# A recurrence and a binarised FFN on eight cores: work of VectorE moved to GpSimd and TensorE, and cut into narrower pieces

## The chip, the cores and the metric

One Trainium2 chip, eight cores, one program on all of them, with no exchange between cores. The metric is the device time of the slowest core in microseconds. The kernel before took 3438.3 us (median of 3 runs, 3436.58 to 3439.08).

## What is computed

For each of four sequences x of 8192 rows and 1024 columns (cut from the reference):

```python
xn = layernorm(x)                               # per row
Bx = xn @ W_B.T + b_B
h[t] = tanh(A * h[t-1] + Bx[t])                 # 8192 steps, one after the other
s = h @ W_C.T + b_C
bw1, bw2 = alpha1 * sign(w1), alpha2 * sign(w2) # alpha: mean |w| of a row
g = silu(gelu(xn @ bw1.T + b1) @ bw2.T + b2)
y = x + s * g
```

## The kernel before, in words

Two cores share a sequence. The recurrence needs all earlier rows, so each core runs 8192 steps of it: the first 4096 over the first half of its sequence (for the odd core the real state, for the even core masked away by a table `amtab`), the next 4096 over its own half, for which it also computes the FFN and the output. All other work is dealt out between the steps.

**A step.** The 1024 columns of h lie as 8 columns on 128 partitions, in three chains of 3, 3 and 2 columns. A step is three scans on VectorE (L772: u = A*h + Bx, as a scan over pairs) and three tanh on ScalarE (L900: u to h). The scan of chain w at step t waits for tanh t-1 of that chain, the tanh for the scan. h lies in PSUM (tile `pk`), A and Bx in SBUF (`d`, a ring of 512 rows). From step 4096 to 4224 both inputs of a scan lie in SBUF (`atab` and `d`).

**The plan.** Every engine walks through the same loop over t from 0 to 8191, and tables made ahead of time say which further instruction it issues behind the step's own (`*_AT`, `*_STEP`). `place(free, start, n)` takes the first n free steps from `start`; `DVE_FREE` gives VectorE at most one further instruction in a step, as a rule, and `ACT_FREE` the same for ScalarE. 5737 of the steps carry such an instruction on VectorE. Each engine, and each DMA queue with it, works in order: an instruction that waits holds all behind it.

**The further work, by stage.** (1) Layernorm tile n (64 tiles of 128 rows, 32 of the first half for Bx, 32 of the own half for the FFN; one per 64 steps): SP loads `xq`; VectorE takes 8 statistics of 128 columns (L606) and one aggregate (L611); GpSimd makes rsq = (var+eps)^-0.5 in two instructions of one column (L592, L596; the second is a power); VectorE normalises in 16 pieces of 64 columns (L619; 8 of 128 for the tiles below 4); TensorE transposes (L965), and VectorE copies to `xsT` or `xmT` in 4 pieces of 256 bf16 columns (L639). (2) Bx: TensorE (L1052 to L1055), evicted by ScalarE (L928). (3) Steps 24 to about 1000: 32 chunks of the weights: ScalarE takes the sign (L910), VectorE the absolute value in 8 pieces of 256 (L806), TensorE sums the absolute values to alpha (L1066, L1069); steps 1024 to 1028 copy alpha to `al1`, `al2` (L814, L816). (4) From step FS = 1053 a chunk of 128 hidden units every G = 13 steps: TensorE F1 (L1083, 8 matmuls of 256 columns), VectorE times alpha (L787) and plus b1 (L798), two pieces of 128 columns each, ScalarE gelu (L944). (5) F2 (L1100) over 32 chunks into `acc`, every 104 steps (`p_base(h)`); then VectorE z1 = acc*alpha (L688), z2 = z1+b2 (L694), ScalarE tanh(z/2) (L953), VectorE q = (tanh+1)*z (L701), in 4 pieces of 128 columns each, and q goes to DRAM. (6) From step 4224 every 64 steps: VectorE copies h out (L659, pieces of 24 to 132 columns), TensorE multiplies by W_C into `wc_ps` (L986, L989), VectorE takes 0.5*s*q (L669) and adds x (L676), 4 pieces of 128 each, SP stores y.

Of the kernel before, what the change touches and what calls it, by code (L numbers as in the profile page):

```python
# [13 lines left out]
D = 1024  # L14
# [17 lines left out]
W2N = 8  # L32
G = 13
# [99 lines left out]
def place_ln(n):  # L133
    st = place(DVE_FREE, LN_BASE[n], 9)
    nm = place(DVE_FREE, st[8] + 5, n_norm(n))
    ev = place(DVE_FREE, nm[-1] + (12 if n < 4 else 9), 4)
    LN_LAST[n] = nm[-1]
    for i, t in list(enumerate(st)) + list(enumerate(nm, 11)) + list(enumerate(ev, 31)):
        LN_AT[t] = (n, i)
        LN_STEP[n, i] = t  # L140
# [6 lines left out]
B0_STEP = LN_STEP[1, 34] + 2  # L147
# [3 lines left out]
ABS_STEP = {}  # L151
for _c in range(HC):
    _s = max(SIGN_STEP[16 * _c + 15] + 2, ABS_STEP[8 * _c - 1] + 1 if _c else 0)
    for _p, _t in enumerate(place(DVE_FREE, _s, 8, 2)):
        ABS_STEP[8 * _c + _p] = _t
AL_STEP = {_c: ABS_STEP[8 * _c + 7] + 2 for _c in range(HC)}

ALV_STEPS = place(DVE_FREE, AL_STEP[HC - 1] + 24, 5)
FS = ALV_STEPS[4] + 19

BC_AT = {_t: _n for _n, _t in enumerate(place(DVE_FREE, 300, 16, 2))}
FS += -FS % G
assert LN_STEP[NPREP - 1, 34] < FS
# [16 lines left out]
ZM_AT, ZA_AT, GL_AT = {}, {}, {}  # L180
for _g in range(NI * HC):
    for _f in range(2):
        ZM_AT[FS + G * _g + 6 * _f] = (_g, _f)
        ZA_AT[FS + G * _g + 6 * _f + 1] = (_g, _f)
        GL_AT[FS + G * _g + 6 * _f + 3] = (_g, _f)
for _t in list(ZM_AT) + list(ZA_AT):
    assert DVE_FREE[_t]
    DVE_FREE[_t] = False
# [39 lines left out]
EV = ("z1", "z2", "q")  # L228
EV_STEP = {}
TH_STEP = {}  # L230
for _h in range(NPS):
    _s = p_base(_h) + 67
    for _n in range(8):
        EV_STEP[_h, _n] = _s = place(DVE_FREE, _s, 1)[0]
# [3 lines left out]
    for _n, _t in enumerate(place(DVE_FREE, _s + 2, 4)):  # L238
        EV_STEP[_h, 8 + _n] = _t
for _h in range(NPS - 1):  # L240
    assert EV_STEP[_h, 11] < TH_STEP[_h + 1, 0]
for _n in range(NPREP, NLN):
    place_ln(_n)
for _n in range(1, NLN - 1):
    assert LN_STEP[_n, 34] < LN_LAST[_n + 1] and LN_LAST[_n] < LN_STEP[_n + 1, 8]
for _b in range(1, NB // 2):
    assert LN_STEP[LN_OF["s", 2 * _b + 1], 34] < bx_step(_b, 0) + 1

CLR_STEP = place(DVE_FREE, LN_STEP[NLN - 1, 34] + 1, 1)[0]
# [33 lines left out]
for _t, _k, _x in _ev:  # L283
# [18 lines left out]
def build_nc():  # L302
# [10 lines left out]
    b2_d = nc.dram_tensor("b2", [128, D], F32, kind="ExternalInput").ap()  # L313
# [5 lines left out]
    xnt_d = nc.dram_tensor("xnt_d", [NI, 128, DC * 256], BF16, kind="Internal").ap()  # L319
    q_d = nc.dram_tensor("q_d", [HALF, D], F32, kind="Internal").ap()  # L320

    with ExitStack() as ctx:
# [24 lines left out]
        mvq = sb("mvq", 2)  # L347
        veq = sb("veq", 1)
        rsq = sb("rsq", 1)
        cneg = sb("cneg", 1)  # L350
        onesd = sb("onesd", 1)
# [13 lines left out]
        b2_sb = sb("b2_sb", D)  # L365
# [46 lines left out]
        al1_ps = pk[1].ap()[:, 0:HC]  # L412

# [35 lines left out]
        s_f1, s_zm, s_zp, s_gl, s_f2 = sm("s_f1"), sm("s_zm"), sm("s_zp"), sm("s_gl"), sm("s_f2")  # L449
        s_z1, s_z2, s_th, s_q = sm("s_z1"), sm("s_z2"), sm("s_th"), sm("s_q")  # L450
# [9 lines left out]
        def _(sync):  # L460
# [11 lines left out]
            sync.dma_start(out=b2_sb, in_=b2_d).then_inc(s_c[9], 16)  # L472
            for t in range(T):
# [15 lines left out]
                if t in XM_ST:  # L489
                    n = XM_ST[t]  # L490
                    i = LN_TILES[n][1] // 2
                    sync.wait_ge(s_eq, 4 * (n + 1))
                    sync.dma_start(out=xnt_d[i, :, :], in_=xmT).then_inc(s_xst, 16)
                if t in XF_AT:
# [4 lines left out]
                    sync.dma_start(out=xfT[i % 2], in_=xnt_d[i, :, :]).then_inc(s_xf[i % 2], 16)  # L499
                if t == FS - 32:  # L500
# [54 lines left out]
            for n, (c0, c1) in enumerate(((0, 512), (512, 768), (768, 1024))):  # L555
                sync.wait_ge(s_o, 8 * j + c1 // 256)
# [7 lines left out]
        def _(gpsimd):  # L564
# [603 lines left out]
```

## Time and profile before

| | us |
|---|---|
| median of 3 runs | 3438.3 |
| the profiled execution | 3437.29 |
| its span, first to last instruction, slowest core (6) | 3435.7 |
| spans of the other cores | 3414.1 to 3435.5 |
| VectorE busy, 30366 instructions | 3167.1 (92%) |
| ScalarE busy, 27145 instructions | 2723.4 (79%) |
| TensorE busy, 10280 matmuls | 2135.0 (62%) |
| GpSimd busy, 149 instructions | 56.6 (2%) |

The span is 1.6 us below the execution's own time. "Busy" is the time in which at least one instruction of the engine runs, so three scans that overlap count once. Mean times of instructions contain their latency and can be added up only where they do not overlap. A row of the timeline merges equal instructions that follow on one another: its first number is the start, its second the time to the end of the last.

### The profile page before, as it was taken

To read this page: it belongs to the slowest core of one execution; us is meant where nothing else is said; L and a number is where in the kernel's file an instruction comes from. 1 tells how busy PE (TensorE), PEld (TensorE's weight loads), DVE (VectorE), ACT (ScalarE), POOL (GpSimd) and SP (SyncE) were. 2 spreads that over 40 slices of the span, in tenths; PEclk is the share of its full clock that TensorE was granted. 3 is DMA by queue.
4 is the path that set the end of the run, shared out by engine and by line. 5 is a ranking of instruction groups with operands and counts; after the bars stand their busy time and mean duration, and the time that the engine had idled before them with its cause. 6 is when DMAs were issued, how large, how long until landed. Compare 5 with 4: busy or idle time off the path is not lost.

```text
span 3435.7 us, 88589 instructions; the slowest of 8 cores (3414.1 to 3435.7 us)
## 1 busy us (share of the span) xinstructions
PE 2135.0 (62%) x10280; PEld 1146.5 (33%) x10280; DVE 3167.1 (92%) x30366; ACT 2723.4 (79%) x27145; POOL 56.6 (2%) x149
## 2 busy tenths in 40 slices
PE   4676754566556665566666676666766666666652
PEld 3444432333333333333333333333333333333210
DVE  8999989999999999999998898998999989998888
ACT  7888877777777777778887787777787877787776
POOL 0000000000000000000000000000000000000000
PEclk7666655777777778777878887888788888887775
DMA  5444422666566666566656775666666656656551
GB/s 182 151 156 158 143 83 88 174 177 189 172 179 182 183 179 187 175 190 174 179 173 181 194 191 174 200 182 202 184 187 205 199 182 203 187 183 198 146 166 49
DMA packets 429931, 591.54 MB, mean 172 GB/s; under 512 B 48016, under 2 KB 310416, under 8 KB 425238
## 3 DMA queue, kind: packets, MB, share of 16 engines
q1 hardware_dynamic: 427968, 583.74, 56.6%
q14 instruction: 502, 4.11, 0.5%
q0 software_dynamic: 1216, 2.11, 0.4%
q8 instruction: 95, 1.56, 0.2%
q10 hardware_dynamic: 150, 0.02, 0.0%
HBM read 529.05 MB, written 58.72 MB: 171 GB/s over the span
## 4 chain that ended last, share of the span: by engine, by line
DVE 65%; ACT 20%; PE 6%; DMA 5%; issue 3%; SPq 1%; DVEq 0%; ACTq 0%
DVE pk L772 38%; ACT pk L900 14%; DVE xnq L619 6%; DVE pk L787 5%; DVE pk L798 5%; DMA w2r<-s_d 4%; DVE stq L606 3%; ACT d L928 2%; DVE pk L688 1%; PE pk L1100 1%; DVE zb L694 1%; DVE qb L701 1%; PE pk L1055 1%; PE pk L1083 1%; DVE pk L669 1%
## 5 line engine op out<-in xcount | busy, mean ns | idle before, releaser
L900 ACT ACTIVATE pk<-pk 128x3 f32<-128x3 f32 x24189 | 2368.4, 157 | 677.9 <-DVE pk L772 51.5
L772 DVE TENSOR_TENSOR_SCAN pk<-pk,d 128x6 f32<-128x6 f32 x24189 | 2476.1, 163 | 218.6 <-ACT pk L900 6.0
L1083 PE MATMUL pk<-xfT,w1r 128*128 128x256 bf16 x4096 | 701.6, 329 | 780.8 <-ACT h_odd L944 368.5
L1083 PEld LDWEIGHTS pk<-xfT,w1r 128*128 128x128 bf16 x4096 | 442.3, 114 | 1046.3 <-issue 932.0
L1100 PE MATMUL pk<-w2r,h_odd 128*128 128x512 bf16 x1024 | 339.6, 439 | 118.1 <-DMA w2r<-s_d 115.1
L1055 PE MATMUL pk<-xsT,wb_sb 128*128 128x256 bf16 x1984 | 332.0, 324 | 0.0
L619 DVE TENSOR_SCALAR xnq<-xq,mvq,rsq 128x64 bf16<-128x64 f32 (+1 forms) x992 | 300.8, 304 | 1.2 <-POOL rsq L579 1.0
L787 DVE TENSOR_TENSOR pk<-pk,al 128x128 f32<-128x128 f32 x1024 | 292.4, 286 | 0.8 <-PE pk L1083 0.4
L798 DVE TENSOR_TENSOR pk<-pk,b_sb 128x128 f32<-128x128 f32 x1024 | 292.6, 286 | 0.0
L1055 PEld LDWEIGHTS pk<-xsT,wb_sb 128*128 128x128 bf16 x1984 | 204.1, 113 | 86.3 <-issue 24.0
L1100 PE MATMUL pk<-w2r,stage 128*128 128x512 bf16 x512 | 170.0, 421 | 94.4 <-DMA w2r<-s_d 93.7
L1100 PEld LDWEIGHTS pk<-w2r,h_odd 128*128 128x128 bf16 x1024 | 111.6, 109 | 284.8 <-issue 243.2
L928 ACT ACTIVATE d<-pk 128x86 f32<-128x86 f32 x744 | 177.0, 238 | 5.8 <-PE pk L1055 5.8
L1100 PE MATMUL pk<-w2r,raw 128*128 128x512 bf16 x512 | 163.6, 438 | 25.8 <-DMA w2r<-s_d 25.2
L910 ACT ACTIVATE stage<-raw 128x128 bf16<-128x128 f32 x512 | 155.3, 303 | 0.0
L989 PE MATMUL pk<-wc_sb,hsT 128*128 128x512 bf16 x496 | 155.2, 469 | 0.0
L1066 PE MATMUL pk<-onesd,raw 128*128 128x1 f32 x512 | 100.3, 326 | 69.7 <-DVE raw L806 69.7
L606 DVE BATCH_NORM_STATS2 stq<-xq 128x6 f32<-128x128 f32 x512 | 142.5, 279 | 0.7 <-DMA xq<-xp 0.7
L944 ACT ACTIVATE h_odd<-pk 128x128 bf16<-128x128 f32 x512 | 139.7, 273 | 0.0
L965 PE MATMUL pk<-ident,xnq 128*128 128x128 bf16 x512 | 76.8, 268 | 95.1 <-DVE xnq L619 94.8
L1066 PEld LDWEIGHTS pk<-onesd,raw 128*128 128x128 f32 x512 | 101.4, 300 | 87.6 <-issue 87.5
L1100 PEld LDWEIGHTS pk<-w2r,stage 128*128 128x128 bf16 x512 | 53.6, 105 | 189.4 <-issue 172.3
(85 smaller groups left out, 1479.9 us busy)
## 6 DMA issues: line engine op xcount, KB each, us to landing
w2r<-s_d SPq DMA_DIRECT2D x2048, 128.0 KB, 3.9
w1r<-s_d SPq DMA_DIRECT2D x512, 256.0 KB, 4.0
raw<-w SPq DMA_DIRECT2D x32, 1024.0 KB, 5.9
xq<-xp SPq DMA_DIRECT2D x32, 512.0 KB, 4.5
s_d<-stage SPq DMA_DIRECT2D x64, 256.0 KB, 5.4
xq<-xm SPq DMA_DIRECT2D x32, 512.0 KB, 4.3
q_d<-qb SPq DMA_DIRECT2D x64, 256.0 KB, 2.2
raw<-xm SPq DMA_DIRECT2D x32, 512.0 KB, 5.6
```

Of the source, the lines that this page charges most:

```text
L606: i = vector.bn_stats(out=stq[:, 6 * i_:6 * i_ + 6], in_=xq[n % 2][:, 128 * i_:128 * (i_ + 1)])
L619: i = vector.tensor_scalar(out=xnq[:, cs], in0=xq[n % 2][:, cs], scalar1=mvq[:, 0:1], scalar2=rsq, op0=ALU.subtract, op1=ALU.mult)
L772: i = vector.tensor_tensor_scan(out=u_ps(w, bk, t % 8), data0=h_in, data1=d1s[:, sl, 2 * c0:2 * (c0 + n)], initial=0.0, op0=ALU.mult, op1= ...
L787: i = vector.tensor_tensor(out=cs, in0=cs, in1=al1[:, c:c + 1].to_broadcast([128, 128]), op=ALU.mult)
L798: i = vector.tensor_tensor(out=cs, in0=cs, in1=b1_sb[:, c:c + 1].to_broadcast([128, 128]), op=ALU.add)
L900: i = scalar.activation(out=h_out, in_=pairs(u_ps(w, bk, t % 8)), func=AF.Tanh)
L910: i = scalar.activation(out=stage[c % 2][:, 128 * p:128 * (p + 1)], in_=raw[c % 4][:, 128 * p:128 * (p + 1)], func=AF.Sign)
L928: i = scalar.activation(out=d1r[:, l0 + B3[p]:l0 + B3[p + 1], ec, 1], in_=bx_ps[ec % 2][:, B3[p]:B3[p + 1]], func=AF.Copy)
L1055: i = tensor.matmul(out=bx_ps[ec % 2], lhsT=wb_sb[:, D * dc + 128 * ec:D * dc + 128 * (ec + 1)], rhs=xsT[b % 2][:, 256 * dc:256 * (dc + 1) ...
L1066: tensor.matmul(out=al1_ps[:, c:c + 1], lhsT=raw[c % 4][:, 128 * dc:128 * (dc + 1)], rhs=onesd, start=(dc == 0), stop=(dc == DC - 1))
L1083: i = tensor.matmul(out=f1_ps[g % 2], lhsT=w1r[g % 3][:, 128 * dc:128 * (dc + 1)], rhs=xfT[i_ % 2][:, 256 * dc:256 * (dc + 1)], start=(dc ...
L1100: i = tensor.matmul(out=acc, lhsT=hbuf[i_ % 2][k][:, 128 * s:128 * (s + 1)], rhs=w2r[n % W2N], start=(k == 0), stop=(k == HC - 1))
```

## The change

The diff, cut to its core; the semaphore counts that follow from the new number of pieces are left out.

- Normalisation (all tiles but the first): one GpSimd instruction of 1024 columns behind rsq, in place of VectorE's pieces; the transposes of a tile wait for it as a whole. Tile n's aggregate goes to `mvq[n % 2]`. The copies after the transposes become 8 pieces of 128 bf16 columns.
- Absolute values: GpSimd takes |w| = w * sign(w) in two halves of 1024 columns for a chunk.
- b1 and b2 enter the PSUM sums on TensorE as b/alpha, each in three bf16 parts on 3 partitions: one more matmul for each F1 chunk and one ahead of each F2 sum. The quotients are made once, on GpSimd, with a power of -1: 32 columns for b1 at step 1025, twice 512 columns (on 3 partitions) for b2 at step 1034. L798 and L694 go.
- F1 times alpha is three pieces of 86, 85 and 86 columns; F2 times alpha (straight to `zb`) and 0.5*s*q (straight to `yo`) five pieces of 103 or 102.
- (tanh+1)*z is two GpSimd instructions of 512 columns; adding x to the output is one for each 512 columns. The splitting of b_C into three parts also goes to GpSimd (step 300).

```diff
@@ the plan
 def place_ln(n):
     st = place(DVE_FREE, LN_BASE[n], 9)
-    nm = place(DVE_FREE, st[8] + 5, n_norm(n))
-    ev = place(DVE_FREE, nm[-1] + (12 if n < 4 else 9), 4)
-    LN_LAST[n] = nm[-1]
+    LN_LAST[n] = st[8] + (13 if n < 4 else 24)
+    ev = place(DVE_FREE, LN_LAST[n] + (12 if n < 4 else 18), NE)
...
+ABS_STEP = {2 * _c + _f: SIGN_STEP[16 * _c + 8 * _f + 7] + 2 for _c in range(HC) for _f in range(2)}
+AL_STEP = {_c: ABS_STEP[2 * _c + 1] + 20 for _c in range(HC)}
+ALV_STEPS = place(DVE_FREE, AL_STEP[HC - 1] + 20, 9)
+B1_STEP = ALV_STEPS[0] + 1
+B1E_STEP = place(DVE_FREE, ALV_STEPS[0] + 26, 1)[0]
+B2_STEP = ALV_STEPS[8] + 2
+FS = B1E_STEP + 18
...
-    _s = p_base(_h) + 67
-    for _n in range(8):
+    _s = p_base(_h) + 69
+    for _n in range(5):
@@ gpsimd, in the loop over t
+                if t in ABS_AT:
+                    i = gpsimd.tensor_tensor(out=cs, in0=cs, in1=stage[c % 2][:, 1024 * f:1024 * (f + 1)], op=ALU.mult)
+                if t == B1_STEP:
+                    i = gpsimd.tensor_tensor(out=thb[:, 0:HC], in0=al1, in1=cone.to_broadcast([128, HC]), op=ALU.pow)
...
+                if t == B2_STEP:
+                    for f in range(2):
+                        i = gpsimd.tensor_tensor(out=thb[0:3, :], in0=al2[0:3, cs], in1=cone[0:3, :].to_broadcast([3, 512]),
+                                                 op=ALU.pow)
+                        i = gpsimd.tensor_tensor(out=b2_sb[0:3, cs], in0=b2_sb[0:3, cs], in1=thb[0:3, :], op=ALU.mult)
+                    thirds(b2_hi, b2_sb, s_b2, 4, 4)
                 if t in LN_AT and LN_AT[t][1] == 8:
...
+                    gpsimd.wait_ge(s_tq, n)
+                    i = gpsimd.tensor_scalar(out=xnq, in0=xq[n % 2], scalar1=mvq[n % 2][:, 0:1], scalar2=rsq,
+                                             op0=ALU.subtract, op1=ALU.mult)
+                if t in Q_AT:
+                    i = gpsimd.tensor_scalar(out=thb, in0=thb, scalar1=1.0, scalar2=None, op0=ALU.add)
+                    i = gpsimd.tensor_tensor(out=qb[s], in0=thb, in1=zb[s], op=ALU.mult)
+                if t in OADD_AT:
+                    i = gpsimd.tensor_tensor(out=yo[j % 2][:, cs], in0=yo[j % 2][:, cs], in1=xo[j % 2][:, cs], op=ALU.add)
@@ tensor
+                    i = tensor.matmul(out=f1_ps[g % 2], lhsT=b1r[0:3, 128 * c:128 * (c + 1)], rhs=ones[0:3, :],
+                                      start=False, stop=True)
...
+                            tensor.wait_ge(s_b2, 8)
+                            tensor.matmul(out=acc, lhsT=ones[0:3, 0:128], rhs=b2_hi[0:3, 512 * f:512 * (f + 1)],
+                                          start=True, stop=False)
```

`thirds` is eight GpSimd instructions of 512 columns on 3 partitions (twice two halves, a product and a sum each). By the new plan FS is 1079 (before 1053), the first F2 stands at step 1443, and 4600 steps carry no further instruction on VectorE (before 2455).

## Rows read from the trace of the kernel before

**Rows 1.** The page: the chain that ended last, by engine.

```profile
DVE 65%; ACT 20%; PE 6%; DMA 5%; issue 3%; SPq 1%; DVEq 0%; ACTq 0%
```

**Rows 2.** Timeline of VectorE near the end: stretches of steps with scans alone.

```profile
3346.22 3.11 DVE L772 TENSOR_TENSOR_SCAN pk<-pk,d 128x6 f32<-128x6 f32 x24
3349.24 0.24 DVE L659 CAST hsT<-pk 128x88 bf16<-128x88 f32 x1
3349.42 10.35 DVE L772 TENSOR_TENSOR_SCAN pk<-pk,d 128x6 f32<-128x6 f32 x78
...
3359.87 2.25 DVE L772 TENSOR_TENSOR_SCAN pk<-pk,d 128x6 f32<-128x6 f32 x17
```

**Rows 3.** Timeline of VectorE: 15 steps with a normalisation piece each.

```profile
285.88 0.31 DVE L772 TENSOR_TENSOR_SCAN pk<-pk,d 128x6 f32<-128x6 f32 x3
286.10 0.30 DVE L619 TENSOR_SCALAR xnq<-xq,mvq,rsq 128x64 bf16<-128x64 f32 x1
...
292.39 0.31 DVE L772 TENSOR_TENSOR_SCAN pk<-pk,d 128x6 f32<-128x6 f32 x3
```

**Rows 4.** Timeline of VectorE: F1 times alpha, then plus b1.

```profile
1003.54 0.31 DVE L772 TENSOR_TENSOR_SCAN pk<-pk,d 128x6 f32<-128x6 f32 x3
1003.76 0.29 DVE L787 TENSOR_TENSOR pk<-pk,al 128x128 f32<-128x128 f32 x1
1003.96 0.30 DVE L772 TENSOR_TENSOR_SCAN pk<-pk,d 128x6 f32<-128x6 f32 x3
1004.17 0.29 DVE L798 TENSOR_TENSOR pk<-pk,b_sb 128x128 f32<-128x128 f32 x1
1004.37 0.30 DVE L772 TENSOR_TENSOR_SCAN pk<-pk,d 128x6 f32<-128x6 f32 x3
```

**Rows 5.** VectorE's groups of instructions by shape: count, busy us, mean ns, idle before.

```profile
L798 DVE TENSOR_TENSOR pk<-pk,b_sb 128x128 f32<-128x128 f32 x1024 | 292.6, 286 | 0.0
L787 DVE TENSOR_TENSOR pk<-pk,al 128x128 f32<-128x128 f32 x1024 | 292.4, 286 | 0.8 <-PE pk L1083 0.4 <-issue 0.4
L619 DVE TENSOR_SCALAR xnq<-xq,mvq,rsq 128x64 bf16<-128x64 f32 x960 | 290.6, 303 | 0.3 <-issue 0.3
...
L669 DVE SCALAR_TENSOR_TENSOR pk<-pk,raw 128x128 f32<-128x128 f32 x248 | 71.0, 286 | 9.8 <-PE pk L989 9.8
...
L659 DVE CAST hsT<-pk 128x102 bf16<-128x102 f32 x31 | 7.8, 250 | 0.0
L659 DVE CAST hsT<-pk 128x84 bf16<-128x84 f32 x31 | 7.1, 230 | 0.0
```

**Rows 6.** Scans (L772) in two stretches: us, busy us (count), granted clock, DMA.

```profile
1330.00:1460.00 130.00, 95.11 (x942) 0.81 0.62 184
...
2440.00:2590.00 150.00, 114.15 (x1111) 0.83 0.65 193
```

**Rows 7.** GpSimd's groups: power, product with sum, two memsets; mean ns.

```profile
L596 POOL TENSOR_TENSOR rsq<-veq,cneg 128x1 f32<-128x1 f32 x63 | 34.7, 551 | 5.2
L592 POOL TENSOR_SCALAR veq<-mvq 128x1 f32<-128x1 f32 x63 | 13.6, 216 | 1654.9 <-DVE mvq L611 1654.9
...
L568 POOL MEMSET zero<- 128x512 bf16 x1 | 0.5, 522 | 0.0
L569 POOL MEMSET ones<- 128x256 bf16 x1 | 0.3, 312 | 0.0
```

**Rows 8.** VectorE's groups: scans with both inputs in SBUF.

```profile
L772 DVE TENSOR_TENSOR_SCAN pk<-atab,d 128x6 f32<-128x6 f32 x256 | 32.1, 172 | 3.8
```

**Rows 9.** TensorE's groups: the matmuls that add b_B, 3 rows by 256 columns.

```profile
L1052 PE MATMUL pk<-ones,bB_sb 3*128 3x256 bf16 x248 | 80.7, 325 | 14.8 <-DVE raw L676 13.8 <-ACT d L928 0.6 <-issue 0.2
```

**Rows 10.** DMA issues: KB each, median us to landing.

```profile
w2r<-s_d SPq DMA_DIRECT2D x2048, 128.0 KB, 3.9
```

**Rows 11.** Waits: F2's matmuls for their weights (total us, times, longest).

```profile
PE pk L1100 <- DMA w2r<-s_d: 233.9, 247, 4.6
```

**Rows 12.** Busy us (counts) of PE, PEld, DVE, ACT, POOL; clock, DMA, GB/s.

```profile
1945.00:1950.00 5.00, 1.44 (x5) 0.80 (x6) 1.03 (x12) 0.60 (x7) 0.00 (x0) 0.50 0.99 309
```

More of the change, by code:

```diff
@@ L32 @@
 W2N = 8
+NE = 8
+Z3 = (0, 86, 171, 256)
+C5 = (0, 103, 206, 308, 410, 512)
 G = 13
@@ L176, in f2_step @@
     return p_base(h) + 4 * (k // 2)
-ZM_AT, ZA_AT, GL_AT = {}, {}, {}
+ZM_AT, GL_AT = {}, {}
 for _g in range(NI * HC):
     for _f in range(2):
[L183 to L186, printed above, removed]
+        GL_AT[FS + G * _g + 3 * _f + 6] = (_g, _f)
+    for _p in range(3):
+        ZM_AT[FS + G * _g + 2 * _p] = (_g, _p)
+for _t in ZM_AT:
     assert DVE_FREE[_t]
@@ L217 @@
         WCM_STEP[_j, _f] = _s
-        _s += 13
-        for _n in range(25 if _f else 12, 33 if _f else 20):
+        _s += 15
+        for _n in range(25 if _f else 12, 30 if _f else 17):
             _s = place(DVE_FREE, _s, 1)[0]
@@ L346, in build_nc @@
         stq = sb("stq", 48)
-        mvq = sb("mvq", 2)
+        mvq = [sb(f"mvq{p}", 2) for p in range(2)]
         veq = sb("veq", 1)
@@ L350, in build_nc @@
         cneg = sb("cneg", 1)
+        zc = sb("zc", 1)
+        cone = sb("cone", 1)
         onesd = sb("onesd", 1)
@@ new lines, in _ @@
+                if t == B1_STEP:
+                    gpsimd.wait_ge(s_c[8], 16)
+                    i = gpsimd.tensor_tensor(out=thb[:, 0:HC], in0=al1, in1=cone.to_broadcast([128, HC]), op=ALU.pow)
+                    i._wait_ge(s_alv, 1)
+                    i.then_inc(s_b1, 1)
+                    i = gpsimd.tensor_tensor(out=b1_sb, in0=b1_sb, in1=thb[:, 0:HC], op=ALU.mult)
+                    i._wait_ge(s_b1, 1)
+                    i.then_inc(s_b1, 1)
+                    for r in range(3):
+                        cs = slice(HC * r, HC * (r + 1))
+                        i = gpsimd.tensor_copy(out=b1q[:, cs], in_=b1_sb)
+                        i._wait_ge(s_b1, 2 * r + 2)
+                        i.then_inc(s_b1, 1)
+                        if r < 2:
+                            i = gpsimd.tensor_tensor(out=b1_sb, in0=b1_sb, in1=b1q[:, cs], op=ALU.subtract)
+                            i._wait_ge(s_b1, 2 * r + 3)
+                            i.then_inc(s_b1, 1)
@@ L719, in _ @@
             vector.wait_ge(s_mr, 2)
-            for i_ in (*range(9), *range(11, 19), *range(31, 35)):
+            for i_ in (*range(9), *range(11, 19), *range(31, 31 + NE)):
                 ln(0, i_)
@@ L1072, in _ @@
                     i.then_inc(s_al, 1)
+                if t == B1_STEP + 14:
+                    i = tensor.transpose(out=b1_ps, in_=b1q, identity=ident)
+                    i._wait_ge(s_b1, 7)
+                    i.then_inc(s_b1t, 1)
                 if t in F1_AT:
```

338 lines of the change are left out of this document (173 added, 165 removed).

## The prediction

> **What bounds the kernel.** I read the spans of the cores first (0.6% apart, so one core speaks for all), then the busy times, then the chain of waits, and last single steps in the timeline. VectorE is busy 92% of the span, and the chain that ended last runs 65% on VectorE, 20% on ScalarE, 6% on TensorE, 5% on DMA [rows 1]. The reader is to see a loop that cannot be widened, scan, tanh, scan, tanh, 8192 times, in which one engine is nearly full. So the question is what a step costs bare, and what it costs with a further VectorE instruction in it.
>
> Bare: from 3346.22 to 3349.42 lie 24 scans, 8 steps, in 3.20 us, 400 ns each, the last with an 88-column copy in it; the next 26 steps take 10.45 us, 402 ns each, the last with a longer copy [rows 2]. That is the latency of scan and tanh, and VectorE is not what holds it. With a normalisation piece of 64 columns: 15 steps from 285.88 to 292.39, 434 ns [rows 3]. With F1 times alpha 0.42 us, with plus b1 0.41 us [rows 4]. So a piece of 286 to 303 ns [rows 5] overfills the gap between the last scan of a step and the first of the next, by 34 ns or by 10 to 20; the 88-column copy does not [rows 2], and copies of 84 and 102 columns take 230 and 250 ns [rows 5]. The gap is full somewhere between 250 and 286 ns.
>
> **Part 1, what VectorE gets back.** I cost it twice. By stretches: an undisturbed piece of the first half has 942 scans, 314 steps, in 130 us, 414.0 ns a step; one of the second half 1111 scans, 370.3 steps, in 150 us, 405.0 ns [rows 6]. Behind the change the first half has lost normalisation, absolute values and b1, and all that is left is short (the pieces of 85 to 103 columns should last 230 to 255 ns, like the copies), but for 8 statistics and one aggregate for each tile, which stay. I put a step at 400.5 ns: 4096 x 13.5 + 4096 x 4.5 = 73.7 us saved. By instructions: 960 normalisation pieces x 34 ns = 32.6 us; 1024 pairs of times alpha and plus b1, 0.83 us a pair against two bare steps of 0.80 [rows 4], of which I take 20 to 30 ns for the rounding, 20 to 31 us; some 1770 pieces more that go or shrink (768 behind F2, 496 at the output such as [rows 5]'s L669, 256 absolute values, 252 copies), at some 7 ns each, 12 us. Sum 65 to 76. I take **73**. Ahead of the first scan, four copies more for the first tile: 0.5 us.
>
> **Part 2, what moves to GpSimd.** No row shows GpSimd on many columns but memsets: 522 ns for 512 columns, 312 for 256, so 0.82 ns a column and 102 fixed [rows 7]. That is the lower end of a rate. The upper end is the one-column product-and-sum, 216 ns less 102, if all of it were the column: 114 ns. The memset is nearer, as its fixed part shows that a one-column instruction is mostly not its column; I take twice its rate, 1.6 ns, because an operation reads as well. A normalisation of 1024 columns is then 1.8 us, in 24 steps (9.6 us) between the aggregate and the transposes; half a chunk's absolute values 1.8 us, in 20 steps (8 us); (tanh+1)*z twice 1.0 us, in the 8 steps (3.2 us) until SP fetches q; an output sum 1.0 us, in 6 steps. In all some 226000 columns, 362 us of 3400. So it is hidden, and up to 7 ns a column it would be; behind a late normalisation stand the transposes, behind them F1 on TensorE's queue, and then VectorE. I cost it at nothing.
>
> The **powers** are another matter. One of one column takes 551 ns against 216 for the product-and-sum [rows 7], so between 0.82 and 335 ns a column. For b1 there are 32 columns, 0 to 11 us; VectorE asks for the result 25 steps (10 us) later. For b2 there are 1024 columns, 0.8 to 343 us, and ten more instructions of 512 columns, some 10 us, all in one block of GpSimd's queue from step 1034. Behind that block stands tile 19, whose aggregate comes at step 1064 and whose transposes are due at 1089, ahead of F1's chunk 2 on TensorE; VectorE needs that chunk at 1105. That is 71 steps, 28 us, less 5 for normalisation, transposes and F1: a cover of 23 us, so 13 for the powers. What goes beyond stops all eight cores' recurrences, one for one. Neither row shows a second column of a power, so I take the middle in ratio of the two ends, 17 ns: 17 us, **4 us** over the cover.
>
> **Part 3, TensorE, SP and DMA.** 1024 more matmuls of 3 rows by 256 columns and 64 of 512, at 325 ns or less [rows 9] at most 333 us and some 30, on an engine that idles 1300. A chunk of F1 is issued 16 steps (6.4 us) before VectorE wants it, and nine matmuls at 325 ns are 2.9 us: hidden. b1 makes a round trip through DRAM from step 1051, on SP's queue, which stands meanwhile: two transfers of at most 3.9 us [rows 10] against 28 steps until VectorE wants chunk 0. Hidden. F2's evictions start 2 to 3 steps later, a microsecond of slack more, which the faster steps use up.
>
> **What stays.** Some time is lost where F2's weights land late: TensorE waits 233.9 us for them [rows 11], mostly unseen, but from 1945 to 1950 VectorE issues 12 instructions instead of some 50 while the DMA engines are 99% busy [rows 12]. The steps of the whole span average some 416 ns (3435.7 less 30 at both ends, by 8192), against 409.5 in the two undisturbed stretches: about 50 us in such gaps and in the first quarter. I leave the gaps as they are, as the traffic does not change.
>
> **The sum**, against the profiled execution's 3437.3 us, 1.0 below the median: 3437.3 - 73 + 0.5 + 4 = 3368.8, say **3368 us**.
>
> **A rule against the trace.** From step 4096 to 4224 scans read both inputs from SBUF, and take 172 ns there as elsewhere, with GpSimd all but idle [rows 8]. The Trainium skill, SBUF - State Buffer, section Who interferes with whom, says that a VectorE instruction with two SBUF inputs and a GpSimd instruction that reads SBUF shut each other out, while one SBUF input leaves GpSimd alone; no run here shows it yet. By it some 3000 GpSimd columns in that stretch (tile 63, two q's) would cost 2 to 5 us, and the sum would be some 3372; I leave them out.
>
> **The rivals.** (1) *The b2 block decides.* At 335 ns a column the powers take 343 us, VectorE stands 343 + 10 - 23 = 330 us once, and the time is 3365 + 330 = 3695. For it: the one power that the trace shows [rows 7]. Against: it is a single column, whose time may be latency. Slower than before from (73 + 13) / 1024 = 84 ns a column; between 20 and 80 the kernel is faster, but by less (3370 to 3430). Chance 0.11 for slower, 0.11 for the part between. (2) *GpSimd's work holds VectorE up* wherever the two run side by side: at the lowest rate 226000 columns are 185 us, all of it lost gives 3365 + 185 = 3550. The trace neither shows nor excludes it, as GpSimd is busy 2%; the same goes for a rate above 8 ns a column, at which each of 60 tiles is late. Chance 0.05. (3) *The late weights eat it.* The same bytes in 2% less time meet DMA engines that are full in bursts [rows 12]; if the 50 us double in the second half, the time is 3395 to 3420. Against: the gaps come from bursts, and the mean share is 0.65 [rows 6]. Chance 0.10. (4) *Nothing comes of it*: the shorter pieces still overfill the gap, three in a row of them where two were longer, and only the normalisation's part is gained and lost again. 250 ns copies speak against it [rows 5]. 3437, chance 0.04.
>
> **Chances and range.** A measurement of this kernel tells 0.2%, 7 us, from no change. The forecast, 3340 to 3395, has 0.59; faster in all 0.59 + 0.11 + 0.10 = 0.80; within 0.2% 0.04; slower 0.11 + 0.05 = 0.16. The range runs from 3335 (all steps at 399 ns, fewer late weights) through rivals 1's middle and 3 up to 3440; what lies outside is the slower end, 0.16, and little below.
>
> **What would show it.** Right: some 3600 VectorE instructions beside the scans where there were 5790; a step of 400 to 402 ns in undisturbed stretches of both halves; GpSimd's normalisation under 3 us; F2 without a wait at step 1443. Wrong: a single gap of VectorE behind step 1089, some 440 to 450 us into the span, as long as GpSimd's powers; scans that last longer while GpSimd works; steps above 405 ns with an 86-column piece in them; more or longer waits for F2's weights.

## The result, and the profile of the changed kernel

The changed kernel takes 3553.1 us (median of 4 runs, 3546.4 to 3557.5), the kernel before 3438.7 beside it; the ratio is 1.0329 [1.0309, 1.0349]. It is **slower by 3.3%**, where 3368 was forecast, in a range of 3335 to 3440. The profiled execution took 3554.5 us, the span of its slowest core 3552.9.

The page of the kernel after: busy times, VectorE and GpSimd in 40 slices, and the two lines of the chain that ended last.

```profile
PE 2286.6 (64%) x10857; PEld 1147.6 (32%) x10857; DVE 2926.0 (82%) x28225; ACT 2711.0 (76%) x27145; POOL 872.9 (25%) x495
...
DVE  7888830788898898988888888888888888888887
...
POOL 4654599312222222222111111111111111101110
...
DVE 43%; ACT 31%; PE 10%; POOL 5%; DMA 5%; issue 4%; SPq 1%; ACTq 0%; DVEq 0%; POOLq 0%
DVE pk L845 32%; ACT pk L943 22%; POOL thb L654 5%; DVE pk L856 5%; DMA w2r<-s_d 5%; ACT stage L954 2%; ACT d L972 2%; PE pk L1162 2%; DVE stq L701 2%; PE pk L1136 2%; PE pk L1102 2%; ACT h_odd L988 1%; PE pk L1036 1%; ACT thb L997 1%; DVE zb L774 1%
```

What was meant to go is gone: of 30366 instructions of VectorE 28225 are left, and its share in the chain fell from 65% [rows 1] to 43%. But one GpSimd line, L654, holds 5% of the chain, and in the sixth and seventh slice VectorE drops to 3 and 0 while GpSimd stands at 9. That line is the power for b2. GpSimd's groups, costliest first (count, busy us, mean ns of one, idle before):

```profile
L673 POOL TENSOR_SCALAR xnq<-xq,mvq,rsq 128x1024 bf16<-128x1024 f32 x63 | 238.5, 3786 | 7.1 <-PE pk L1009 0.4
L654 POOL TENSOR_TENSOR thb<-al,cone 3x512 f32<-3x512 f32 x2 | 163.8, 81915 | 0.1
L629 POOL TENSOR_TENSOR raw<-raw,stage 128x1024 f32<-128x1024 f32 x64 | 135.7, 2122 | 155.7 <-ACT stage L954 155.7
...
L634 POOL TENSOR_TENSOR thb<-al,cone 128x32 f32<-128x32 f32 x1 | 5.5, 5452 | 4.8 <-DVE al L864 4.8
```

A power of 512 columns takes 81.9 us: **160 ns a column** (81915 / 512). The one for b1 takes 170 (5452 / 32) on 128 partitions, so the price goes by columns and hardly by partitions. The timeline of GpSimd, of TensorE and of VectorE around it (the square brackets give the idle time before and what ended it):

```profile
456.30 81.92 POOL L654 TENSOR_TENSOR thb<-al,cone 3x512 f32<-3x512 f32 x1
538.29 1.25 POOL L659 TENSOR_TENSOR b_sb<-b_sb,thb 3x512 f32<-3x512 f32 x1
539.62 81.91 POOL L654 TENSOR_TENSOR thb<-al,cone 3x512 f32<-3x512 f32 x1
...
632.02 0.19 POOL L665 TENSOR_SCALAR veq<-mvq 128x1 f32<-128x1 f32 x1
632.29 0.55 POOL L669 TENSOR_TENSOR rsq<-veq,cneg 128x1 f32<-128x1 f32 x1
632.95 3.78 POOL L673 TENSOR_SCALAR xnq<-xq,mvq,rsq 128x1024 bf16<-128x1024 f32 x1
```

```profile
636.79 1.03 PE L1009 MATMUL pk<-ident,xnq 128*128 128x128 bf16 x8 [167.24 <-POOL xnq L673]
637.62 1.91 PE L1136 MATMUL pk<-xfT,w1r 128*128 128x256 bf16 x8
639.46 0.39 PE L1143 MATMUL pk<-ones,b1r 3*128 3x256 bf16 x1
```

```profile
479.89 1.92 DVE L845 TENSOR_TENSOR_SCAN pk<-pk,d 128x6 f32<-128x6 f32 x15
639.89 0.26 DVE L856 TENSOR_TENSOR pk<-pk,al 128x86 f32<-128x86 f32 x1 [158.07 <-PE pk L1143]
640.05 0.30 DVE L845 TENSOR_TENSOR_SCAN pk<-pk,d 128x6 f32<-128x6 f32 x3
```

Read from the bottom up. VectorE stands 158.1 us at its first piece of F1's chunk 2, step 1105. The chunk comes late because TensorE has stood 167.2 us at tile 19's transposes, which are ahead of it on its queue; these wait for the normalisation L673, which stands on GpSimd's queue behind the b2 block. The block takes 632.02 - 456.30 = 175.7 us, 163.8 of them powers, so 17.6 us of it were covered. Without that one gap, by subtraction, the kernel would have taken 3553.1 - 158.1 = 3395 us.

The rest of the gain, in scans by stretch. First one stretch of before, then four of after (us, busy us and count of the scans, granted clock, DMA share, GB/s):

```profile
60.00:440.00 380.00, 274.17 (x2683) 0.63 0.45 146
```

```profile
60.00:440.00 380.00, 286.82 (x2760) 0.67 0.45 147
...
1240.00:1390.00 150.00, 115.48 (x1113) 0.78 0.63 186
2071.00:2171.00 100.00, 78.23 (x747) 0.85 0.65 204
3336.00:3436.00 100.00, 78.18 (x747) 0.76 0.47 143
```

Three scans make a step: 413.0 ns in the first thousand steps (the same stretch of before holds 2683 scans, 424.9 ns a step), 404.3 in an undisturbed piece of the first half and 401.6 in two of the second, against 414.0 and 405.0 [rows 6].

### The profile page after: what moved, and what is told of

Its sections match the earlier page's. It is cut to its first block, busy times and chain, and to the rows that moved or that the text cites. A ratio compares the mean times of both kernels' runs of the same rounds, so it can differ in the third digit from the quotient of the medians.

```text
span 3552.9 us, 88211 instructions; the slowest of 8 cores (3525.2 to 3552.9 us)
## 1 busy us (share of the span) xinstructions
PE 2286.6 (64%) x10857; PEld 1147.6 (32%) x10857; DVE 2926.0 (82%) x28225; ACT 2711.0 (76%) x27145; POOL 872.9 (25%) x495
## 4 chain that ended last, share of the span: by engine, by line
DVE 43%; ACT 31%; PE 10%; POOL 5%; DMA 5%; issue 4%; SPq 1%; ACTq 0%; DVEq 0%; POOLq 0%
DVE pk L845 32%; ACT pk L943 22%; POOL thb L654 5%; DVE pk L856 5%; DMA w2r<-s_d 5%; ACT stage L954 2%; ACT d L972 2%; PE pk L1162 2%; DVE stq L701 2%; PE pk L1136 2%; PE pk L1102 2%; ACT h_odd L988 1%; PE pk L1036 1%; ACT thb L997 1%; DVE zb L774 1%
## 5 line engine op out<-in xcount | busy, mean ns | idle before, releaser
L845 DVE TENSOR_TENSOR_SCAN pk<-pk,d 128x6 f32<-128x6 f32 x24189 | 2524.3, 165 | 420.1 <-ACT pk L943 23.4
L1136 PE MATMUL pk<-xfT,w1r 128*128 128x256 bf16 x4096 | 680.4, 322 | 550.8 <-ACT h_odd L988 258.1
L856 DVE TENSOR_TENSOR pk<-pk,al 128x85 f32<-128x85 f32 (+1 forms) x1536 | 371.2, 242 | 159.8 <-PE pk L1143 159.6
L691 POOL TENSOR_TENSOR raw<-raw 128x512 f32<-128x512 f32 x62 | 78.3, 1262 | 986.4 <-DVE raw L762 986.3
L683 POOL TENSOR_SCALAR thb<-thb 128x512 f32<-128x512 f32 x64 | 95.5, 1493 | 769.5 <-ACT thb L997 769.5
L673 POOL TENSOR_SCALAR xnq<-xq,mvq,rsq 128x1024 bf16<-128x1024 f32 x63 | 238.5, 3786 | 7.1 <-PE pk L1009 0.4
L972 ACT ACTIVATE d<-pk 128x86 f32<-128x86 f32 x744 | 177.4, 238 | 17.7 <-PE pk L1102 17.7
L1009 PE MATMUL pk<-ident,xnq 128*128 128x128 bf16 x512 | 51.0, 255 | 215.1 <-POOL xnq L673 204.7
L665 POOL TENSOR_SCALAR veq<-mvq 128x1 f32<-128x1 f32 x63 | 11.9, 189 | 695.7 <-DVE mvq L708 695.1
L629 POOL TENSOR_TENSOR raw<-raw,stage 128x1024 f32<-128x1024 f32 x64 | 135.7, 2122 | 155.7 <-ACT stage L954 155.7
L1143 PE MATMUL pk<-ones,b1r 3*128 3x256 bf16 x512 | 162.8, 318 | 1.9 <-DMA b1r<-b_s 1.9
L654 POOL TENSOR_TENSOR thb<-al,cone 3x512 f32<-3x512 f32 x2 | 163.8, 81915 | 0.1
```

The lines of the kernel that those rows point to most:

```text
L654: i = gpsimd.tensor_tensor(out=thb[0:3, :], in0=al2[0:3, cs], in1=cone[0:3, :].to_broadcast([3, 512]), op=ALU.pow)
L673: i = gpsimd.tensor_scalar(out=xnq, in0=xq[n % 2], scalar1=mvq[n % 2][:, 0:1], scalar2=rsq, op0=ALU.subtract, op1=ALU.mult)
L845: i = vector.tensor_tensor_scan(out=u_ps(w, bk, t % 8), data0=h_in, data1=d1s[:, sl, 2 * c0:2 * (c0 + n)], initial=0.0, op0=ALU.mult, op1= ...
L856: i = vector.tensor_tensor(out=cs, in0=cs, in1=al1[:, c:c + 1].to_broadcast([128, Z3[p + 1] - Z3[p]]), op=ALU.mult)
L972: i = scalar.activation(out=d1r[:, l0 + B3[p]:l0 + B3[p + 1], ec, 1], in_=bx_ps[ec % 2][:, B3[p]:B3[p + 1]], func=AF.Copy)
L1136: i = tensor.matmul(out=f1_ps[g % 2], lhsT=w1r[g % 3][:, 128 * dc:128 * (dc + 1)], rhs=xfT[i_ % 2][:, 256 * dc:256 * (dc + 1)], start=(dc ...
```

## The experiments

**1. The powers away from GpSimd** (the full computation). 1/alpha for b2 is made by VectorE in eight pieces in free steps from 1120 on; GpSimd multiplies only. All further edits but those of 2 to 4 are made on this version, called version 1 below.

```diff
-                        i = gpsimd.tensor_tensor(out=thb[0:3, :], in0=al2[0:3, cs], in1=cone[0:3, :].to_broadcast([3, 512]),
-                                                 op=ALU.pow)
...
+                if t in B2V_STEP:
+                    p = B2V_STEP.index(t)
...
+                    i = vector.reciprocal(out=qb[p // 4][0:3, 128 * (p % 4):128 * (p % 4 + 1)],
+                                          in_=al2[0:3, 128 * p:128 * (p + 1)])
```

> The whole computation, with 1/alpha2 taken by VectorE (eight reciprocals of 3x128 in free steps from 1120 on) in place of GpSimd's two powers. Theory A (GpSimd's queue is held 164 us by the powers, and the recurrence stands for what exceeds a cover of about 18 us): the single gap of 158 us goes, nothing else changes, and the time is 3553 less 158, so 3395, 43 us below the kernel before. Rival B (GpSimd's share of the work holds VectorE up all along, and the gap only hides it): the time stays at or above the 3438 of the kernel before.

3407.8 us (3399.1 to 3413.6), ratio 0.9907 [0.9890, 0.9924]. The gap is gone: with the two powers off GpSimd's queue (the ten other instructions for b2 stay on it, behind the last reciprocal) the change is worth 1%. The median is 13 us above the 3395 that was expected; 8 of these were not traced. The others are the reciprocals: one of 128 columns makes a step of 1.08 us out of one of 0.40, some 5 us in all:

```profile
500.11 0.93 DVE L872 RECIPROCAL qb<-al 3x128 f32<-3x128 f32 x1
500.97 0.23 DVE L841 TENSOR_TENSOR_SCAN pk<-pk,d 128x6 f32<-128x6 f32 x3
```

**2. No power at all** (the quotient b2/alpha is left out; the product that follows stays).

```diff
-                                                 op=ALU.pow)
+                                                 op=ALU.mult)
```

> The two instructions stay in their place in GpSimd's queue, with their 3x512 operands, but multiply instead of raising to a power, so b2/alpha2 is left out. Theory A: an instruction of 512 columns takes about 1.25 us instead of 81.9, the block shrinks from 176 to 14 us, under its cover of 18 us, no gap, 3395 us. Rival C (it is not the power but the length of the block, its ten other instructions and the semaphore hand-overs): a gap of tens of us stays.

3398.6 us in a single run, beside 3440.0 for the kernel before: the change with products in place of the two powers saves 41 us.

**3. A quarter of the power** (128 of 512 columns; the other quotients are left out).

```diff
-                        i = gpsimd.tensor_tensor(out=thb[0:3, :], in0=al2[0:3, cs], in1=cone[0:3, :].to_broadcast([3, 512]),
-                                                 op=ALU.pow)
+                        i = gpsimd.tensor_tensor(out=thb[0:3, 0:128], in0=al2[0:3, 512 * f:512 * f + 128],
+                                                 in1=cone[0:3, :].to_broadcast([3, 128]), op=ALU.pow)
```

> The powers on 128 of the 512 columns of each half; the quotient of the other columns is left out. Theory A with a cost by the column: 160 ns x 128 = 20.5 us each, a block of 41 + 12 = 53 us, less the cover of 18 us: one gap of 35 us, and 3395 + 35 = 3430. If the cost is a fixed one per instruction: 82 us each, a gap of 158 us, 3553. If the cover is larger than 53 us: no gap.

3430.7 us in a single run. Its timelines, GpSimd's and VectorE's:

```profile
455.88 20.72 POOL L654 TENSOR_TENSOR thb<-al,cone 3x128 f32<-3x128 f32 x1
...
509.21 0.19 POOL L665 TENSOR_SCALAR veq<-mvq 128x1 f32<-128x1 f32 x1
```

```profile
517.09 0.26 DVE L856 TENSOR_TENSOR pk<-pk,al 128x86 f32<-128x86 f32 x1 [35.66 <-PE pk L1143]
```

A quarter of the columns takes a quarter of the time (162 ns each), and the block of 53.3 us leaves a gap of 35.7: cover 17.7, as with the whole power. The loss is the block less its cover, one for one.

**4. The powers in the kernel before** (two powers whose results are not read, on GpSimd's queue at step 1034; no other work changed; the first q waits for them, as their output borrows its buffer).

```diff
+                if t == 1034:
...
+                    for f in range(2):
+                        i = gpsimd.tensor_tensor(out=qb[f][0:3, :], in0=al2[0:3, 512 * f:512 * (f + 1)],
+                                                 in1=cone[0:3, :].to_broadcast([3, 512]), op=ALU.pow)
```

> The kernel before, whole, with nothing changed but two GpSimd powers of 3x512 columns at step 1034, whose results are not used. Theory A: they hold GpSimd 164 us; behind them stands rsq of tile 19 (aggregate at step 1068), for which VectorE's first normalisation piece waits at step 1073: a cover of 39 steps, 16 us, so one gap of about 148 us and 3438 + 148 = 3586. Rival (the gap needs the rest of the change, such as the normalisation on GpSimd): no gap, 3438.

3599.4 us in a single run. GpSimd, and the instruction of VectorE that stands for it:

```profile
463.23 163.83 POOL L597 TENSOR_TENSOR qb<-al,cone 3x512 f32<-3x512 f32 x2 [9.91 <-DVE al L828]
627.14 0.19 POOL L602 TENSOR_SCALAR veq<-mvq 128x1 f32<-128x1 f32 x1
```

```profile
628.00 0.32 DVE L629 TENSOR_SCALAR xnq<-xq,mvq,rsq 128x64 bf16<-128x64 f32 x1 [144.88 <-POOL rsq L606]
```

The same 164 us, and a gap of 144.9 us, without any other part of the change. Here the normalisation itself waits, for its rsq. The powers alone make the kernel slow; that the normalisation had moved to GpSimd is not needed for it. The time is 159 us above the kernel before: 14 more than the gap, 10 of them behind step 4224, where the time of the cores of one execution differs by more than that (1619 to 1641 us in the kernel before).

**5. ScalarE's separate wait.** In the first thousand steps the changed kernel lets ScalarE stand at a wait instruction for GpSimd's absolute values. The wait goes onto the Sign instruction itself.

```diff
-                        scalar.wait_ge(s_ab, 2 * (c - 2) + p // 8 + 1)
                     i = scalar.activation(out=stage[c % 2][:, 128 * p:128 * (p + 1)],
                                           in_=raw[c % 4][:, 128 * p:128 * (p + 1)], func=AF.Sign)
+                    if p % 8 == 0 and c >= 2:
+                        i._wait_ge(s_ab, 2 * (c - 2) + p // 8 + 1)
```

> The reciprocal version, with ScalarE's wait for the absolute values (64 times in the first 1000 steps) written as the sign instruction's own wait instead of an instruction of its own. Theory D (a wait that is long fulfilled still costs ScalarE's queue about 73 ns, as the steps behind it went from 446 to 518 and from 399 to 471 ns): those steps fall back by some 73 ns, 60 x 73 = 4.4 us in all, hardly to be told in the time (3395 to 3404). Rival (the sign itself waits for GpSimd): the steps stay as long.

3398.7 us (3389.1 to 3409.4), ratio 0.9887 [0.9861, 0.9913]. From 60 to 440 us it gets through 2778 scans where version 1 gets through 2760: 410.4 against 413.0 ns a step, 2 to 3 us over a thousand steps. The totals of the two versions overlap, so the 9 us between their medians are not shown to be this edit's. The step with the wait, 413 ns without one, has a median of 475 ns in version 1 and of 440 here, where another separate wait is left beside it.

**6. F1's pieces wide again**: two of 128 columns for three of 85 or 86; and **7.** that together with the edit of experiment 5.

```diff
-Z3 = (0, 86, 171, 256)
+Z3 = (0, 128, 256)
```

> The reciprocal version, with F1 times alpha in two pieces of 128 columns instead of three of 85 and 86. Theory E (a piece over some 260 ns overfills the gap of a step): each of 1024 pieces costs a step 10 to 15 ns, 10 to 15 us in all; an undisturbed stretch of the second half goes from 402 to 405 ns a step, and the time from 3404 to 3417. Rival (the width does not matter any more once VectorE has free steps around): 402 ns and the same time, with 512 instructions less.

> Both edits together, each tried alone before: F1 evicted in two pieces of 128 columns, and ScalarE's wait for the absolute values put on the Sign instruction itself, on the version with reciprocals on VectorE. Full computation. If the pieces of VectorE have room to spare in a group of steps (the excess of one is taken back in the free step behind it): same as either alone, 3395 to 3408. If a step's excess adds up: 10 us above the version with the Sign edit alone, some 3409.

3405.5 us (3400.0 to 3413.3), ratio 0.9914 [0.9894, 0.9933], and 3406.6 (3402.3 to 3421.4), ratio 0.9920 [0.9891, 0.9949]. The totals of narrow and wide pieces cannot be told apart, though they alone would not exclude 10 us. The steps can: those under 0.6 us from step 1443 to 7700 average 403.4 ns in experiment 6 (mean of the cores) and 402.9 in version 1, 3 us in all. A 128-column piece lasts 0.28 us and lengthens its own step (median 419 ns), but a free step behind it runs shorter (390). Here a free step and the next with a piece take 0.82 us (1248.51 to 1249.33):

```profile
1248.29 0.29 DVE L852 TENSOR_TENSOR pk<-pk,al 128x128 f32<-128x128 f32 x1
1248.51 0.71 DVE L841 TENSOR_TENSOR_SCAN pk<-pk,d 128x6 f32<-128x6 f32 x6
1249.14 0.28 DVE L852 TENSOR_TENSOR pk<-pk,al 128x128 f32<-128x128 f32 x1
1249.33 2.71 DVE L841 TENSOR_TENSOR_SCAN pk<-pk,d 128x6 f32<-128x6 f32 x21
```

**8. The normalisation back on VectorE** (8 or 16 pieces as in the kernel before; the absolute values stay on GpSimd).

```diff
-                    i = gpsimd.tensor_scalar(out=xnq, in0=xq[n % 2], scalar1=mvq[n % 2][:, 0:1], scalar2=rsq,
-                                             op0=ALU.subtract, op1=ALU.mult)
...
-    LN_LAST[n] = st[8] + (13 if n < 4 else 24)
+    nm = place(DVE_FREE, st[8] + 5, n_norm(n))
+    LN_LAST[n] = nm[-1]
```

> The reciprocal version, with normalisation back on VectorE in 16 pieces of 64 columns (8 of 128 for the first tiles), as in the kernel before. By the prediction's term, 960 x 32 ns and 24 x 65 ns: 32 us slower, 3404 + 32 = 3436, and 412 ns a step instead of 404 in an undisturbed stretch of the first half. Rival F (what VectorE saves there is lost again to GpSimd's slower instruction, 3.8 us where 1.8 were put): less than half of it, under 16 us.

3474.0 us (3459.6 to 3477.0), ratio 1.0097 [1.0072, 1.0122]: 66 us above version 1, and above the kernel before, which has the same pieces. VectorE, then GpSimd, in this run:

```profile
194.00 0.30 DVE L711 TENSOR_SCALAR xnq<-xq,mvq,rsq 128x64 bf16<-128x64 f32 x1
...
194.44 1.90 DVE L711 TENSOR_SCALAR xnq<-xq,mvq,rsq 128x64 bf16<-128x64 f32 x1
196.26 0.30 DVE L842 TENSOR_TENSOR_SCAN pk<-pk,d 128x6 f32<-128x6 f32 x3
```

```profile
194.14 2.14 POOL L635 TENSOR_TENSOR raw<-raw,stage 128x1024 f32<-128x1024 f32 x1 [2.25 <-ACT stage L958]
```

A piece that elsewhere lasts 0.30 us lasts 1.90 when it starts inside GpSimd's instruction; it ends at 196.34, GpSimd's at 196.28. All 19 pieces that start inside an absolute value's product are held to its end. Of 992 pieces 35 last over 0.4 us, 44 us more than at 0.30 in all; the 910 with no GpSimd instruction beside them last 0.35 at most. From 60 to 440 us this version makes 2498 scans where version 1 makes 2760: 456.4 ns a step against 413.0, 43 us over a thousand steps, of which 36 lie in 24 held pieces. The other 23 us: in the profiled executions the steps from 1120 to 4096 are 26 us longer than in version 1, 8 of these in 11 pieces held later (beside GpSimd's instructions for (tanh+1)*z); the last 4096 steps, where no tile is normalised, are not longer. What the pieces that are not held cost there was not taken apart.

The Trainium skill, SBUF — State Buffer, section Who interferes with whom, states it: copy, cast and tensor_scalar can take a two-port mode, and then VectorE and GpSimd shut each other out for a whole instruction. This trace agrees (1.90 us beside 2.14).

**9. The absolute values back on VectorE** (the normalisation stays on GpSimd), the same lock from the other side.

```diff
-                    i = gpsimd.tensor_tensor(out=cs, in0=cs, in1=stage[c % 2][:, 1024 * f:1024 * (f + 1)], op=ALU.mult)
...
+                    cs = raw_i[c % 4][:, 256 * p:256 * (p + 1)]
+                    i = vector.tensor_scalar(out=cs, in0=cs, scalar1=0x7FFFFFFF, scalar2=None,
+                                             op0=ALU.bitwise_and)
```

> The version with reciprocals on VectorE, but the absolute values go back to VectorE as in the kernel before (eight pieces of 256 columns for each chunk, both sides in SBUF, one tensor input); GpSimd keeps the normalisation. Full computation. Theory H (a VectorE copy-like instruction with SBUF on both sides waits for the end of a GpSimd instruction that is under way, as the normalisation pieces did beside GpSimd's absolute values): of the 256 pieces those that meet one of the 16 normalisations in the first 1000 steps, 3.8 us each, last 1 to 4 us, some 16 to 32 of them, and 20 to 50 us are lost: 3425 to 3455. Rival (the loss with the normalisation on VectorE had to do with its place between statistics and transposes, not with the neighbour on GpSimd): the pieces last 0.2 us, ScalarE has no separate wait for GpSimd any more, and the time is 3395 to 3410.

3429.5 us (3424.9 to 3440.1), ratio 0.9976 [0.9964, 0.9989]: 22 us above version 1. So the direction is that of the lock, but its size is not. 26 of 256 pieces last over 0.35 us, every one beside a GpSimd instruction; they are longer by up to 0.85 us and by 10.4 us in all, not by 1 to 4 us each:

```profile
153.20 0.75 DVE L859 TENSOR_SCALAR raw<-raw 128x256 int32<-128x256 int32 x1
...
154.48 0.28 DVE L859 TENSOR_SCALAR raw<-raw 128x256 int32<-128x256 int32 x1
```

```profile
152.62 3.86 POOL L667 TENSOR_SCALAR xnq<-xq,mvq,rsq 128x1024 bf16<-128x1024 f32 x1
```

Both pieces lie inside one normalisation; one is held for half a microsecond, the other not at all. Where a piece starts decides it. The 13 that start 0.2 to 1.0 us into a normalisation all end 1.33 us into it; the 26 that start 1.4 to 2.7 us into it are not held; the 12 that start 3.0 us into it or later end 0.14 us behind it. So a GpSimd instruction that reads one tensor, as the normalisation does, holds these pieces at its start and at its end, not in its middle. The difference to experiment 8 lies on GpSimd's side: of that version's 17 normalisation pieces that start inside the one-tensor instruction for tanh+1, 1.49 us long, 2 last over 0.4 us; of the 8 that start inside the product behind it, which reads two tensors as the absolute value's does, all. Here the trace differs from what the Trainium skill states in that section, and the measurement decides.

From 60 to 440 us this version makes 2688 scans to version 1's 2760: 424.1 ns a step, 11 us over a thousand. The rest is not in held pieces: it lies in the last 3960 steps, where no absolute value is made. Steps over 0.6 us there cost, beyond 0.40 us each, 41 us in the mean of the cores, and 23 in version 1. The edit has a side effect that may be behind it: with it FS is 1066 and not 1079, so the whole FFN and its loads run 13 steps earlier against the output. That this is the cause is not shown.

**10. and 11. Scans beside GpSimd.** Six more GpSimd instructions of 1024 columns, with an unread result, placed once where scans read two inputs from SBUF (from step 4168) and once where they read one (from step 4276).

```diff
+                if t == 4168:
...
+                    for k in range(6):
+                        i = gpsimd.tensor_scalar(out=xnq, in0=xq[0], scalar1=mvq[1][:, 0:1], scalar2=rsq,
+                                                 op0=ALU.subtract, op1=ALU.mult)
```

> The reciprocal version, with six more GpSimd instructions of 1024 columns (the normalisation again, into a buffer that nobody reads any more, 3.8 us each) from step 4168, while the scans read both inputs from SBUF (until 4224). Theory G (two SBUF inputs and GpSimd's reads shut each other out): steps of 0.6 to 1.1 us instead of 0.40 beside them, 5 to 20 us in all. Rival (the long steps there in the changed kernel came from something else): steps of 0.40.

> The control to the run with six extra GpSimd instructions from step 4168: the same six instructions of 128x1024 (their result is never read; the full computation is done), but from step 4276, where a scan reads one input from PSUM and one from SBUF. Theory G (GpSimd holds up only those VectorE instructions that read two inputs from SBUF): all scans beside the six last as long as without them, steps of 0.40 us, and the 128 steps around them take what they take without the six. Rival (GpSimd holds VectorE up in general, wherever the two run side by side): some six scans of 0.8 us or more beside them, 5 us in all, as from step 4168. Both leave the time near 3405, so the reading is the timeline's.

3401.5 and 3398.4 us, a single run each. GpSimd and VectorE of the first:

```profile
1732.39 23.21 POOL L678 TENSOR_SCALAR xnq<-xq,mvq,rsq 128x1024 bf16<-128x1024 f32 x6 [7.88 <-DVE pk L851]
```

```profile
1736.39 1.61 DVE L851 TENSOR_TENSOR_SCAN pk<-atab,d 128x6 f32<-128x6 f32 x6
...
1740.16 1.22 DVE L851 TENSOR_TENSOR_SCAN pk<-atab,d 128x6 f32<-128x6 f32 x3
```

Of the second, GpSimd and VectorE:

```profile
1782.11 23.18 POOL L678 TENSOR_SCALAR xnq<-xq,mvq,rsq 128x1024 bf16<-128x1024 f32 x6
```

```profile
1785.60 2.33 DVE L851 TENSOR_TENSOR_SCAN pk<-pk,d 128x6 f32<-128x6 f32 x18
```

With two SBUF inputs one step in each GpSimd instruction (3.78 us) is longer by 0.7 to 0.9 us; in 23 us there are 130 scans where version 1 has 165, a loss of 4.7 us. The scan that is held starts 0.2 to 0.3 us into GpSimd's instruction and ends 1.21 to 1.25 us into it, all six times; later ones are not held. With one SBUF input six steps beside the same instruction take 2.33 us, as without it, and no scan lasts over 0.18 us. (There are 160 scans in those 23 us: one step, at 1791.25, takes 1.35 us, as ScalarE waits 0.91 us for TensorE, which had itself waited 1.31 us for a weight.) GpSimd's work does not hold VectorE up in general; it does so where VectorE takes two inputs, or one in a copy-like instruction, from SBUF. The Trainium skill says as much in the same section, but for the size: a scan loses 0.8 us, not the 3.8 that the instruction lasts.

## Why the prediction was wrong

**The step that failed** is in part 2: "Neither row shows a second column of a power, so I take the middle in ratio of the two ends, 17 ns: 17 us, **4 us** over the cover." The runs show 160 ns a column (experiment 3: 162, 4: 160), so 164 us of powers, and 158 us over the cover. Queue, place, followers and the gap's shape were as rival 1 described them; experiments 1 to 4 show that it, and it alone, turns a gain into a loss. By the prediction's own terms a price of 160 gives 3365 + 164 + 10 - 23 = 3516. What is left to 3553 is the cover (17.6 us where 23 were put), 2 us in the block's other instructions, and some 30 us in part 1. The cover was too large for two reasons: the block starts 3.6 us behind step 1034, because the power for b1, 5.45 us where 17 ns a column made 0.5, stands ahead of it on the same queue; and behind the block normalisation, transposes and F1 take 7.9 us where 5 were put, as the normalisation takes 3.8 us and not 1.8.

The rows were not silent. The only power they held cost 335 ns more than its neighbour with one column [rows 7]; 160 is within a factor of 2.1 of that end and a factor of 195 from the memset's. The four lengths measured lie near one line, 0.3 to 0.4 us fixed and 159 ns a column (0.55 us for 1 column, 5.45 for 32, 20.72 for 128, 81.92 for 512), so of the 551 ns of rows 7 some 160 were the column itself. The middle in ratio between a row of the same operation and a row of another one gave the other one half the say. The prediction had worked out that 84 ns a column is the point at which the sign turns, and still gave the side above it 0.11.

**Part 1**, forecast 73 us. By the stretches above: 11.9 ns on the first 1000 steps, 9.7 on the next 3100 and 3.4 on the last 4096 are 12 + 30 + 14 = 56 us, and the time shows 44 beside the gap (3438.7 - 3395). Three sizes were off. A step is not 400.5 ns but 401.6 in the second half and 404.3 in the first. In the first thousand steps it is 413: ScalarE carries a Sign of 0.30 us in every second step, and two steps with one take 0.82 us; the separate waits add 0.06 to 0.1 us to a step now and then (experiment 5: 2 to 3 us of it). ScalarE, in the kernel after:

```profile
207.26 0.30 ACT L954 ACTIVATE stage<-raw 128x128 bf16<-128x128 f32 x1
207.46 0.70 ACT L943 ACTIVATE pk<-pk 128x3 f32<-128x3 f32 x6
208.07 0.30 ACT L954 ACTIVATE stage<-raw 128x128 bf16<-128x128 f32 x1
208.27 0.70 ACT L943 ACTIVATE pk<-pk 128x3 f32<-128x3 f32 x6
208.89 0.30 ACT L954 ACTIVATE stage<-raw 128x128 bf16<-128x128 f32 x1
209.09 0.70 ACT L943 ACTIVATE pk<-pk 128x3 f32<-128x3 f32 x6
209.81 0.31 ACT L954 ACTIVATE stage<-raw 128x128 bf16<-128x128 f32 x1
```

The prediction did not look at that engine for room. And "the gap is full somewhere between 250 and 286 ns" holds for one step, not for a group: experiment 6 puts pieces of 0.28 us back at a cost of some 3 us, so most of what the change saved at F1 came from plus b1 leaving VectorE, not from narrow pieces.

The profiled executions, the gap aside, differ by 41 us: 12 in the first 1000 steps, 29 from there to step 4096 and 7 behind it, less 4 for a first scan that starts later (25.5 us into the span, before 21.8, where 0.5 was forecast; the cores of one execution differ by 2 to 3 us there) and 3 for a longer end behind the last scan (10.9 us, before 7.8), to which the forecast gave nothing. That it is 7 and not 14 behind step 4096 is the scans of the next point, some 3 us, and steps over 0.6 us: in the last 3960 steps these cost, beyond 0.40 us each, 10 to 32 us by core in the kernel before, 19 in the mean, and 11 to 35 in the kernel after, 24 in the mean.

**The rule against the trace** was left out of the sum; by it the stretch from step 4096 would cost 2 to 5 us. (Its "172 ns there as elsewhere" is 4% off: scans of the same shape with h in PSUM take 166 ns. Nothing hangs on it.) Experiment 10 shows that the loss exists, and the kernel after has it too: beside q's product on GpSimd (1865.83, 1.26 us) three steps take 2.25 us in place of some 1.1.

```profile
1865.79 2.25 DVE L845 TENSOR_TENSOR_SCAN pk<-atab,d 128x6 f32<-128x6 f32 x9
```

**GpSimd's rate** was put at 1.6 ns a column and is 3.7 for the normalisation (3786 / 1024) and 2.07 for the absolute values (2122 / 1024); both stayed below the 7 to 8 ns to which they are hidden, so this error cost only 2 us of the cover. The Trainium skill, GPSIMD Engine Reference, Elementwise — side-by-side cycle accounting, gives 4497 ns for an addition of 2048 columns, by which a product of 1024 would take an estimated 2.2 us; the trace's 2.12 agrees.

**Right** were: matmuls for the biases and the round trip of b1 hidden (in version 1 VectorE waits 3.4 us in all for the last matmul of F1, 0.9 at most); rival 2 rejected where scans read one SBUF input (experiment 11); rival 4 rejected. Rival 3, the late weights, did not come in the size that was put, a loss of some 50 us doubled: by the steps over 0.6 us above they cost some 5 us more in the mean of the cores, less than the cores of one execution differ by.

## What to carry to other kernels

Ask of an operation that moves to another engine what its slowest form costs there, and put the whole range against the cover, when a queue shared by all later work stands behind it; where the sign turns inside the range, that is the forecast's first question. Two movements of work may only pay together: with only one of normalisation and absolute values on GpSimd the kernel is 22 or 66 us slower than with both, and 10 and 44 us of that are pieces left on VectorE that GpSimd's instructions hold up. The version with the reciprocals on VectorE and the wait on the Sign, 3398.7 us, beats both kernels.

## What the runs showed that was not expected

- A power on GpSimd costs 160 to 170 ns a column, on 3 partitions as on 128 (81915 ns for 512, 20.7 us for 128, 5452 ns for 32). Laid on 128 partitions, b2's 1024 values would be few columns; that was not tried.
- VectorE's normalisation piece (SBUF to SBUF) beside a two-tensor GpSimd instruction waits to its end: 1.90 us for 0.30. Beside a one-tensor instruction of 3.8 us an absolute value's piece is held only where it starts in the first 1.0 us, until 1.33 us, or behind 3.0 us, until the end; it loses 0.85 us at most.
- A scan with two SBUF inputs loses some 0.8 us for each GpSimd instruction of 3.8 us beside it, always in its first 1.3 us; one with a single SBUF input loses nothing.
